# Token lists in a near and a far part, counts by matmul, and the last six weight chunks issued by ScalarE

### Which function is being tuned?

```python
logits = x @ router_weight                    # 1024 tokens x 16 experts
probs = jax.nn.softmax(logits, axis=-1)
top_vals, top_idx = jax.lax.top_k(probs, 4)
gu = jnp.einsum('th,ehi->eti', x, gate_up_proj)
gate, up = jnp.split(gu, 2, axis=-1)
h = jax.nn.silu(gate) * up
expert_out = jnp.einsum('eti,eih->eth', h, down_proj)
routed = jnp.einsum('te,eth->th', aff, expert_out)
sh = jax.nn.silu(x @ shared_gate_w) * (x @ shared_up_w)
return (routed + sh @ shared_down_w).reshape(B, S, H)
```

### What was edited?

The lists are split into a near part (51 columns, all that the first round of 16 experts and one further unit need) and a far part (144 columns), each with its own marks, matmuls and cast. The prefix sums over the eight token tiles, which VectorE made step by step, become matmuls that accumulate. The number of rounds is worked out later, in a step of its own with its own semaphore, and each engine waits for it. Routing on VectorE and ScalarE stands earlier in their programs. Ternary chunks 18 to 23 are issued from ScalarE's queue, not SyncE's. TensorE waits for the far lists before its loop of experts.

```diff
+NEAR_COLS = (EXPERTS + 1) * UNIT_COLS
+FAR_COLS = SLOT_COLS - NEAR_COLS
...
-        upper = sb("upper", [P, P])
-        ones = sb("ones", [P, P])
+        upper = sb("upper", [P, P], F16)
+        ones = sb("ones", [P, P], F16)
...
-        list_ps = gate_ps[0][:, 0:SLOT_COLS]
+        near_ps, far_ps = gate_ps[0][:, 0:NEAR_COLS], gate_ps[1][:, 0:FAR_COLS]
...
         def rounds_of(eng):
+            eng.wait_ge(rounds_ready, 2)
+            eng.nop(nofuse=True)
             return eng.value_load(rounds[0:1, 0:1], min_val=1, max_val=MAX_ROUNDS)
...
             pieces(0, *shared, 5, PIECES)
-            for c in range(18, 24):
-                load_chunk(c)
             n = rounds_of(sp)
...
             pool.wait_ge(listed, 1)
             gather_rows(lists)
+            pool.wait_ge(listed, 2)
             n = rounds_of(pool)
...
+            def load_chunk(c):
+
+                i, part, k, count, width = chunk_of(c)
+                act.wait_ge(signed, c - CHUNK_RING - len(CHUNKS) + 1)
+                source = io[("f1", "f2", "f3")[i]].rearrange("(k p) m -> p k m", p=P)
+                act.dma_start(chunks[:, c % CHUNK_RING, 0:width].rearrange("p (k m) -> p k m", k=count),
+                              source[:, k:k + count, :]).then_inc(chunk_in[c % CHUNK_RING], 16)
...
             hidden_high(0, 0, HALF)
+            z_high(2)
             silu(0, 1, HALF)
+            z_high(3)
+            hi(0, 2, 1)
             zn_copy(6)
             zn_copy(7)
             hidden_high(0, 1, HALF)
-            z_high(2)
-            z_high(3)
-            hi(0, 2, 1)
+            hi(0, 3, 0)
+            make_ternary(3)
+            hi(0, 3, 1)
+            load_chunk(18)
             silu(0, 2, HALF)
-            make_ternary(3)
+            z_high(4)
+            z_high(5)
...
             hidden_high(0, 7, HALF)
+            load_chunk(22)
             make_ternary(8)
+            hi(1, 0, 0)
+            load_chunk(23)
+            hi(1, 0, 1)
             make_ternary(9)
+            hi(1, 1, 0)
+            hi(1, 1, 1)
             make_ternary(10)
-            hi(1, 0, 0)
-            hi(1, 0, 1)
             make_ternary(11)
-            for j, half in HALVES[2:AHEAD]:
-                hi(1, j, half)
+            hi(1, 2, 0)
...
             def count():
                 pe.wait_ge(mask_ready, 1)
-                T.matmul(ps[:, 0:P], upper[:, :], mask[:, :, :].rearrange("p t e -> p (t e)"), start=True, stop=True)
-                T.matmul(ps[:, P:2 * P], ones[:, :], mask[:, :, :].rearrange("p t e -> p (t e)"),
-                         start=True, stop=True).then_inc(counted, 1)
+                ahead = ps[:, 0:P].rearrange("p (t e) -> p t e", e=EXPERTS)
+                T.matmul(ps[:, 0:P], upper[:, :], mask[:, :, :].rearrange("p t e -> p (t e)"), start=True, stop=False,
+                         skip_group_check=True)
+                for t in range(NT - 1):
+                    later = NT - 1 - t
+                    T.matmul(ahead[:, t + 1:NT, :], ones[:, :], mask[:, t:t + 1, :].to_broadcast([P, later, EXPERTS]),
+                             start=False, stop=(later == 1), skip_group_check=True)
+                for t in range(NT):
+                    mm = T.matmul(ps[:, P:P + EXPERTS], ones[:, :], mask[:, t, :], start=(t == 0), stop=(t == NT - 1),
+                                  skip_group_check=True)
+                mm.then_inc(counted, 1)
...
-            def sum_lists():
+            def sum_near():
 
                 pe.wait_ge(hid_ready, FH + 1)
                 pe.wait_ge(placed, MARKS)
                 for i in range(NT * TOPK):
-                    mm = T.matmul(list_ps, at_row[:, i, :], at_col[:, i, :], start=(i == 0), stop=(i == NT * TOPK - 1))
+                    mm = T.matmul(near_ps, at_row[:, i, :], at_near[:, i, 0:NEAR_COLS], start=(i == 0),
+                                  stop=(i == NT * TOPK - 1))
+                mm.then_inc(list_summed, 1)
+
+            def sum_far():
+
+                pe.wait_ge(hid_ready, FH + 2)
+                pe.wait_ge(placed, MARKS + 1)
+                for i in range(NT * TOPK):
+                    mm = T.matmul(far_ps, at_row[:, i, :], at_far[:, i, :], start=(i == 0), stop=(i == NT * TOPK - 1))
                 mm.then_inc(list_summed, 1)
...
             gate_up(0, 3, 1, HALF)
+            count()
             gate_up(0, 4, 0, HALF)
-            count()
             gate_up(0, 4, 1, HALF)
...
+            sum_near()
             down(0, SHARED, 0, first_unit=True)
-            sum_lists()
             down(0, SHARED, 1, first_unit=True)
-
+            sum_far()
+
+            pe.wait_ge(listed, 2)
             n = rounds_of(pe)
...
-                link(V.tensor_copy(totals[:, :, :], ps[:, P:2 * P].rearrange("p (t e) -> p t e", e=EXPERTS)))
-                for t in range(NT):
-                    link(V.tensor_tensor(run[:, t + 1, :], run[:, t, :], totals[:, t, :], ALU.add))
-                link(V.tensor_tensor(before[:, :, :], ps[:, 0:P].rearrange("p (t e) -> p t e", e=EXPERTS),
-                                     run[:, 0:NT, :], ALU.add))
...
+            def mark_far():
+
+                for i in range(NT * TOPK):
+                    ins = V.tensor_scalar(at_far[:, i, :], place16[:, NEAR_COLS:SLOT_COLS], at_f[:, 1, i:i + 1],
                                           token_ids[:, i // TOPK:i // TOPK + 1], ALU.is_equal, ALU.mult)
                 ins.then_inc(placed, 1)
...
+            lo(0, 3, 0)
+            choose()
             hidden(0, 2, HALF, first_unit=True)
-            choose()
+            lo(0, 3, 1)
             hidden_low(0, 2, HALF)
-            lo(0, 3, 0)
-            affinities()
-            hidden(0, 3, HALF, first_unit=True)
             z_low(4)
             z_low(5)
+            hidden(0, 3, HALF, first_unit=True)
+            number()
+            place()
+            find_places()
+            hidden(0, 4, HALF, first_unit=True)
             hidden_low(0, 3, HALF)
-            lo(0, 3, 1)
-            hidden(0, 4, HALF, first_unit=True)
-            number()
-            hidden_low(0, 4, HALF)
+            mark_near(0)
             hidden(0, 5, HALF, first_unit=True)
-            place()
             z_low(6)
             z_low(7)
             lo(0, 4, 0)
+            mark_near(1)
+            hidden_low(0, 4, HALF)
+            hidden(0, 6, HALF, first_unit=True)
             lo(0, 4, 1)
-            find_places()
-            hidden(0, 6, HALF, first_unit=True)
             hidden_low(0, 5, HALF)
-            mark(0)
             hidden(0, 7, HALF, first_unit=True)
-            mark(1)
+            dve.wait_ge(list_summed, 1)
+            V.tensor_copy(lists[:, 0:NEAR_COLS], near_ps).then_inc(listed, 1)
             hidden_low(0, 6, HALF)
             lo(0, 5, 0)
+            lo(0, 5, 1)
             hidden_low(0, 7, HALF)
-            lo(0, 5, 1)
-            dve.wait_ge(list_summed, 1)
-            V.tensor_copy(lists[:, :], list_ps).then_inc(listed, 1)
-            for j, half in HALVES[0:AHEAD]:
+            count_rounds()
+            affinities()
+            for j, half in HALVES[0:2]:
+                lo(1, j, half)
+            mark_far()
+            for j, half in HALVES[2:AHEAD - 1]:
+                lo(1, j, half)
+            dve.wait_ge(list_summed, 2)
+            V.tensor_copy(lists[:, NEAR_COLS:SLOT_COLS], far_ps).then_inc(listed, 1)
+            for j, half in HALVES[AHEAD - 1:AHEAD]:
                 lo(1, j, half)
```

More of the change, by code:

```diff
@@ L173, in attention_and_experts @@
         at += FH * HALF // 2
-        at_col = early[:, at:at + NT * TOPK * SLOT_COLS // 2].bitcast(F16).rearrange("p (i c) -> p i c", c=SLOT_COLS)
-        at += NT * TOPK * SLOT_COLS // 2
+        near = NEAR_COLS + NEAR_COLS % 2
+        at_near = early[:, at:at + NT * TOPK * near // 2].bitcast(F16).rearrange("p (i c) -> p i c", c=near)
+        at += NT * TOPK * near // 2
+        at_far = early[:, at:at + NT * TOPK * FAR_COLS // 2].bitcast(F16).rearrange("p (i c) -> p i c", c=FAR_COLS)
+        at += NT * TOPK * FAR_COLS // 2
         def per_choice(first, n):
@@ L188, in attention_and_experts @@
         first = (Z_RING + UNIT_COLS) * C
-        logits, elog, mask, before = [per_expert(first + i * one) for i in range(4)]
-        totals, slot_e = [per_expert(at + i * one) for i in range(2)]
+        logits, elog = [per_expert(first + i * one) for i in range(2)]
+        mask = early[:, first + 2 * one:first + 2 * one + one // 2].bitcast(F16).rearrange("p (t e) -> p t e", e=EXPERTS)
+        slot_e = per_expert(at)
         b12 = sb("b12", [D, 2])
@@ L212, in attention_and_experts @@
         expert_ids = sb("expert_ids", [P, EXPERTS])
-        run = sb("run", [P, NT + 1, EXPERTS])
+        load = sb("load", [P, EXPERTS])
         base = sb("base", [P, EXPERTS])
@@ L294, in attention_and_experts @@
         placed = sem("placed")
+        rounds_ready = sem("rounds_ready")
         list_summed = sem("list_summed")
@@ L707, in _ @@
```

(89 more changed lines are left out.)

### Where does the old version spend its time?

The page is one execution under the profiler, slowest core; times in us unless marked ns, Lnnn a source line. Parts: engine busy times, 40 slices in busy tenths (PEclk is TensorE's granted clock), DMA queues, the critical chain, the costliest instruction groups (busy, mean ns, idle before and its releaser), DMA issues. The chain is left out here.

```text
span 990.2 us, 20477 instructions
## 1 busy us (share of the span) xinstructions
PE 924.9 (93%) x7568; PEld 609.5 (62%) x7569; DVE 636.5 (64%) x1299; ACT 543.1 (55%) x857; POOL 149.4 (15%) x174
## 2 busy tenths in 40 slices
PE   5998996999999999999999999999999969984897
PEld 4545543667866766866777767777774438762453
DVE  5388786547755545655556755655674985667776
ACT  3685776456754545654556655655663303233775
POOL 0000101101220220120211120121114731002000
PEclk9999998999999999999999999999999998997999
DMA  8870656777877566686568767866877620000001
GB/s 279 272 259 1 244 168 162 238 222 235 272 249 219 183 216 217 233 247 220 197 214 272 242 232 222 258 227 216 271 231 265 184 82 3 4 3 1 1 22 65
DMA packets 165566, 181.93 MB, mean 184 GB/s; under 512 B 54769, under 2 KB 133105, under 8 KB 165522
## 3 DMA queue, kind: packets, MB, share of 16 engines
q1 hardware_dynamic: 152882, 147.35, 46.7%
q0 software_dynamic: 9936, 32.12, 9.9%
q10 hardware_dynamic: 2704, 1.87, 0.6%
HBM read 155.09 MB, written 14.68 MB: 171 GB/s over the span
## 5 line engine op out<-in xcount | busy, mean ns | idle before, releaser
L1094 DVE SCALAR_TENSOR_TENSOR w_lo<-raw_first,w_hi 128x1024 f16<-128x1024 f32 x144 | 172.7, 1219 | 52.6 <-ACT w_hi L585 52.6
L852 PE MATMUL pa<-x,w_hi 128*128 128x256 f16 (+2 forms) x576 | 171.2, 297 | 3.7 <-DMA x<-early 2.6
L853 PE MATMUL pa<-x,w_hi 128*128 128x256 f16 (+2 forms) x576 | 171.3, 297 | 0.0
L854 PE MATMUL pa<-x,w_lo 128*128 128x256 f16 (+2 forms) x576 | 171.2, 297 | 0.0
L852 PE MATMUL pb<-x,w_hi 128*128 128x256 f16 (+2 forms) x576 | 170.6, 296 | 0.0
L853 PE MATMUL pb<-x,w_hi 128*128 128x256 f16 (+2 forms) x576 | 170.6, 296 | 0.0
L854 PE MATMUL pb<-x,w_lo 128*128 128x256 f16 (+2 forms) x576 | 170.6, 296 | 0.0
L1101 DVE SCALAR_TENSOR_TENSOR between<-pb,between 128x320 f32<-128x320 f32 (+1 forms) x144 | 74.0, 514 | 131.9 <-ACT between L589 131.9
L585 ACT ACTIVATE w_hi<-raw_first 128x1024 f16<-128x1024 f32 x144 | 147.8, 1050 | 14.3 <-PE pt L854 12.9
L1094 DVE SCALAR_TENSOR_TENSOR w_lo<-raw_last,w_hi 128x1024 f16<-128x1024 f32 x72 | 87.7, 1218 | 59.3 <-ACT w_hi L585 59.3
L593 ACT CAST early<-between 128x320 f16<-128x320 f32 (+1 forms) x144 | 68.4, 475 | 95.0 <-DVE between L1101 95.0
(11 more groups left out here) (292 smaller groups left out, 1606.3 us busy)
## 6 DMA issues: line engine op xcount, KB each, us to landing
raw_first<-in_gate_up SPq DMA_DIRECT2D x96, 512.0 KB, 4.9
raw_last<-in_gate_up SPq DMA_DIRECT2D x32, 512.0 KB, 4.0
raw_first<-in_down SPq DMA_DIRECT2D x32, 512.0 KB, 5.4
raw_last<-in_down SPq DMA_DIRECT2D x32, 512.0 KB, 3.6
chunks<-in_f SPq DMA_DIRECT2D x16, 704.0 KB, 5.6
slot_y<-chunks POOLq DMA_DIRECT2D x16, 512.0 KB, 3.3
chunks<-in_f SPq DMA_DIRECT2D x6, 768.0 KB, 4.6
raw_first<-in_sgate SPq DMA_DIRECT2D x6, 512.0 KB, 6.0
```

The lines of the kernel that those rows point to most:

```text
L852: T.matmul(out, hi_a, hi_b, start=first, stop=False, **flags)
L853: T.matmul(out, hi_a, lo_b, start=False, stop=False, **flags)
L854: return T.matmul(out, lo_a, hi_b, start=False, stop=last, **flags)
L1094: V.scalar_tensor_tensor(w_lo[:, j % RING, c], raw[j % RING][:, c], W_SCALE, w_hi[:, j % RING, c], ALU.mult, ALU.subtract).then_inc(split_ ...
```

### How long did it take before?

| | before |
|---|---|
| median of 3 runs | 993.5 us (988.69 to 993.65) |
| span of the profiled execution | 990.2 us (its own time is not listed apart from the three runs) |
| PE busy | 924.9 us, 93% |
| PE weight loads | 609.5 us, 62% |
| DVE busy | 636.5 us, 64% |
| ACT busy | 543.1 us, 55% |
| POOL busy | 149.4 us, 15% |
| mean granted TensorE clock | 0.979 |

### What happened to the run time?

Run time stayed within half a per cent, up by 0.38%.

The changed kernel is slower: it takes 1.0038 of the time of the kernel before, 95% interval 1.0024 to 1.0052. The medians of 20 runs each are 995.44 us (992.2 to 1001.01) after and 993.37 us (988.69 to 995.21) before. Forecast were 988.5 us and a range up to 993.5 us.

The account below looks back on a forecast made before the run. TensorE was taken to set the pace between gate and up and the first expert. Gains of 6.1 + 2.6 + 1 less 4 to 5 us gave about 5 us: 988.5 us, range 984 to 993.5 us.

Parts of the forecast that it names:

- 2 to 3 us at the far end: Ahead of the expert loop: waiting for the far marks, their matmuls and a cast gives back 2 to 3 us.
- the 2.6 us that TensorE stood before the first expert: TensorE's stand until the first expert's rows are there: 2.6 us, expected to go because the gather lies hidden.
- The gap of 6.1 us before the lists: TensorE's stand until VectorE has written the last of 64 marks: 6.1 us, expected to go.
- 1 us waiting for the near marks: Before the near sums: TensorE still waits 1 us for VectorE's near marks, counted as given back.
- the near sums at about 140 us: TensorE's list matmuls for the near part: expected at about 140 us, beside the end of gate and up.
- 10 us for the 32 near pairs: VectorE's near marks with 51 columns: about 0.3 us a pair and 10 us in all.
- No cost on the list matmuls: List matmuls on TensorE (4.58 us before): double in number but run without a stop before them, no net cost.
- 1 us for the count matmuls: TensorE's count matmuls: their longer row gives back about 1 us.
- a low clock as gain: Stretch of the list matmuls, clock 0.66 before: a low clock and small waits together count 1 us of gain.
- Hiding the gather: Gather of the first expert's rows: expected at about 144 us, hidden, so that the 2.6 us stand goes too.
- The first raw weight loads: Loads issued at 155.35 us before: now wait for the round counts, at about 149 us.
- The way to the other side: ScalarE's loads hold back the shared unit, far marks late, expert loop up to 3 us later: 996 us; slower by over 0.5%: 0.11.

### Why was the prediction wrong?

**The main cause.** The prediction let TensorE pay 2 to 3 us at the far end for the far marks, their matmuls and a cast, and it booked as gain the 2.6 us that TensorE stood before the first expert. The marks and matmuls it had right (1.05 us of wait, 2.16 us of matmuls). What it left out is the entry into the loop of experts: reading the count (0.49 us), reading the flag for the narrow form (0.31 us), and above all the first branch over the narrow form (for experts of up to 256 tokens) to the wide one, which takes 4.80 us, with a transfer of 16 KB of code inside it. In the kernel before TensorE's sequencer reached this branch at 169.3 us, while matmuls were still queued until 171.34 us, so only 2.63 us of the entry showed as a stand. In the changed kernel it waits for the far cast after the last queued matmul (ends 173.76 us) and enters only then: the branch starts at 176.0 us, and the first expert at 181.26 us, after a stand of 7.5 us. That is 4.9 us lost: 4.3 us because the branch starts later against the last matmul, and 0.7 us because it takes longer (4.80 against 4.08 us), less 0.1 us for which the rows were waited for. The 4.9 us are more than the 3.8 us by which the kernel is slower (1.0038, interval 1.0024 to 1.0052). Three kernels show it:

- Without the far lists and the wait for them the stand is 4.7 us, the first expert starts 7.8 us earlier (counted, as below, from ScalarE's table load for the first silu, which lies ahead of the change), and the kernel takes 0.9946 of the time before (0.9917 to 0.9975). That also takes 3.2 us of far wait and matmuls away.
- With all the far work kept but done before the second half of the down product, the stand is 4.3 us and the first expert 3.6 us earlier than in the changed kernel. The timed runs (1.0019 of the kernel before, 0.9986 to 1.0052) don't tell it from the changed kernel.
- With the late wait kept, but without the flag and its jump, the stand is 1.9 us, and no instruction transfer lies in it.

The Trainium skill, "Runtime: NRT & Kernel Launch", section "Instruction fetch mechanics", says that a taken branch to code outside what has been fetched ahead stops the engine until a transfer in 16 KiB blocks has brought it. The trace agrees: in the changed kernel one such transfer starts at 178.5 us, within the branch, takes 0.96 us and ends 1.8 us before the first expert; the kernel without the jump has none there. The same branch takes at most 0.21 us at the later experts (23 times in the changed kernel).

**The gap of 6.1 us before the lists.** The prediction said that it would go, with 1 us waiting for the near marks and the near sums at about 140 us. The size was off: the near sums start at 146.02 us after a wait of 4.2 us. Of these 6 us, 2.75 us are an execution whose head ran later. The rest is VectorE's. Its routing does start 3.8 us earlier, as the prediction said (some 4 us). But the term was sized at 10 us for the 32 near pairs, and they took 11.7 us (0.37 us a pair, 129.8 to 135.7 and 138.6 to 144.5 us). A pair in the kernel before took 0.40 us with a column mark of 195 columns instead of 51, so narrower marks save almost nothing. And the product of the seventh block, for which TensorE waits before the near sums, now stands behind all the marks, at 145.27 us; it ends 1.4 us after the last mark.

**No cost on the list matmuls, 1 us for the count matmuls, a low clock as gain.** Right for the lists: 1.39 and 2.16 us where 4.42 us were. The longer row of count matmuls cost nothing (0.49 us where 0.44 us were), not 1 us. Missed was where the low clock falls, which the prediction had counted within 1 us of gain. It is 0.50 to 0.52 after the wait of 4.2 us, as it was after the 6.1 us, but the near sums are so short that the down product gets it: its 96 matmuls take 23.1 us, not 21.05 us.

**Hiding the gather.** The gather is hidden: it is issued at 149.5 us, not 162.3 us, and the first expert's rows no longer decide when it starts. But the 2.6 us were not theirs, though the profile puts that stand down to them. In the kernel before the branch ends at 173.4 us, and the first matmul follows 0.6 us later; in the changed kernel, where the rows were there in time, it follows 0.46 us after the branch's end. So the rows cost some 0.15 us, an estimate from these rows of the two profiles. The other 2.5 us were the end of the entry into the loop, and an earlier gather could not gain them. The first raw weight loads, expected at about 149 us, were issued at 154.84 us (155.35 us before); no wait of TensorE in this stretch is put down to them.

**The way to the other side.** The prediction's case for a slower kernel named loads issued by ScalarE and late far marks, with a start up to 3 us later. The far marks made TensorE wait 1.05 us. The loads were not it: with the six chunks issued by SyncE again the kernel takes 1.0052 of the time before (1.0021 to 1.0082), no better than with them on ScalarE. A gain of about 5 us was forecast and a loss of 3.8 us came; 995.44 us lies above the top of the range, 993.5 us. The loss of 0.38% is still within 0.5%, which had been given 0.43.

**The sum, by stretches.** From the last gate and up matmul to the first expert: waits for VectorE −1.9 us, list matmuls −0.9 us, down product at a low clock +2.1 us, stand at the loop's entry +4.9 us, together +4.2 us. The timed runs say +3.8 us.

**What stays open.** The stand before the first expert is the branch and little else. One profile of each kernel gives (us; negative: the branch starts ahead of the last matmul's end):

| kernel | branch starts, from the last matmul's end | until the 16 KB transfer starts | branch takes | stand |
|---|---|---|---|---|
| before | −2.05 | 1.6 | 4.08 | 2.63 |
| changed | +2.24 | 2.5 | 4.80 | 7.50 |
| changed, without the far lists | −2.18 | 4.1 | 6.46 | 4.74 |
| changed, chunks issued by SyncE again | +2.25 | 1.1 | 3.40 | 6.12 |
| changed, count read earlier | +1.25 | 4.4 | 6.72 | 8.51 |
| changed, far lists ahead of the second down half | −2.16 | 3.6 | 5.98 | 4.29 |
| the same, with the waits taken off the loop's head | −2.29 | 3.6 | 5.98 | 4.15 |

Where the stands of two kernels differ by 1 to 2 us beyond the place of the branch, the branch's own length differs, and in it the time until its transfer starts; from there to its end it is 2.3 to 2.5 us in all seven. Why the transfer starts 1.1 us after the branch in one kernel and 4.4 us in another isn't settled. The DMA share in that time is 0.94 or more in all seven, so other transfers may hold it up, but no experiment isolated that.

### What carries over to other kernels?

Put no wait on late work at the head of a loop or branch whose code is cold: place it before the last long block of queued matmuls, so that register reads, jumps and code fetches run under them. When a data wait in front of such an entry is removed, ask how long the entry itself takes before booking the whole wait as gain: here 2.5 of 2.6 us put down to data were the entry. A stand that the profile calls "issue" can be opened by asking for the register loads and branches at the engine's source lines. And look at what runs first after a stand, since it gets the low clock: list matmuls of 51 columns leave most of it to their successors.

### What did the runs show of the hardware that was not expected?

- A loop's entry with a register flag, a jump and a 16 KB code transfer takes TensorE 5.6 us when nothing hides it (7.5 us with it, 1.9 us without). The branch alone takes 3.4 to 6.7 us the first time in seven kernels, and at most 0.21 us later in the changed kernel. In all kernels with the jump the first expert's matmul starts 2.8 to 3.1 us after that transfer starts.
- A VectorE mark of 51 columns is hardly shorter than one of 195: 296 and 334 ns on average.
- Waits long met, with their empty instruction, made a difference of only 0.14 us at the loop's head (4.29 and 4.15 us of stand, one profile each).
- The first 97 us of the same instructions can take up to 5 us more in one execution than in another (table load at 96.4 to 101.2 us), with a granted clock of 1.00 in one and 0.95 in the other over the first 96 us.
